# Causal stages: the first unit's key rows on ScalarE's DMA queue, and four PSUM banks in turn for the last unit's pieces

### Which function is being tuned?

```python
def _scale_attention(x, ...):          # once for each of 3 weight sets, D = 128, 16 heads of 8
    q, k, v = proj(Wq, bq), proj(Wk, bk), proj(Wv, bv)
    scores = einsum('bhqd,bhkd->bhqk', q, k) * sqrt(hd)
    w = softmax over the keys up to the query's own        # causal
    out = einsum('bhqk,bhkd->bhqd', w, v).transpose(0, 2, 1, 3).reshape(B, Lp, D)
    return layer_norm(out @ Wo.T + bo, g, beta)
# first causal stage: the three outputs side by side @ Wout.T + bout, layer_norm
...
x = x + attn_a(layernorm(x)); x = x + ffn(layernorm(x))    # x: (2, 1024, 128)
x = x + attn_b(layernorm(x)); x = x + ffn(layernorm(x))
```

### Which lines change?

The first unit's twelve transfers of key rows are issued by ScalarE, one step into the stage, instead of by SyncE behind the query rows. The side pieces of the last unit from its first "weigh" on, which run when no scores are left, take banks 7, 0, 1 and 2 in turn, and each kind of piece waits for a count that lies some pieces back ("behind") instead of for all pieces before it.

```diff
-                side = ps[:, 7, :]
+                late = order["weigh", U - 1, 0]
+                behind = {"weigh": 3, "turn": 1, "leave": 1, "mean": 1, "mean2": 1, "var": 0, "var2": 0, "spread": 1, "spread2": 1, "join": 1}
+                first_of = ("weigh", "turn", "leave", "spread", "spread2")
+
+                def side_of(number):
+
+                    return ps[:, (7, 0, 1, 2)[(number - late) % 4] if number >= late else 7, :]
...
@@ SyncE: stack(u, h)
+                                if u == 0 and a == 1:
+                                    continue
...
@@ TensorE: beside(what, u, x)
                             number = order[what, u, x]
+                            side = side_of(number)
+                            ahead = 0
+                            if number >= late:
+                                ahead = min(x, behind[what]) if what in first_of else behind[what]
+                            if number == late:
+                                pe.wait_ge(s1_free, len(FIRST) * 4 * (u0 + U))
                             if number:
-                                pe.wait_ge(side_free, number)
+                                pe.wait_ge(side_free, number - ahead)
...
@@ ScalarE
+                        def stack_first_keys():
+                            act.wait_ge(part_out[1], 16 * (u0 + 1))
+                            for h in range(2):
+                                if u0:
+                                    act.wait_ge(stack_in[h], 192 * u0)
+                                for n, c in enumerate(COMBO_K):
+                                    r = 64 * h + 8 * n
+                                    act.dma_start(ks[0][r:r + 8, :, :],
+                                                  scratch[0, 1, c, 64 * h:64 * h + 64].rearrange("(h d) n -> d h n", d=HD)).then_inc(stack_in[h], 16)
+
                         for g in STEPS:
+                            if g == -3:
+                                stack_first_keys()
```

### Where does the old version spend its time?

How to read it: one execution, slowest core, us unless ns; L and a number is a source line. 1 busy time by engine, 2 the same in 40 slices (tenths; PEclk the granted TensorE clock), 3 DMA queues, 4 the chain that set the end, 5 groups by cost and what they waited for, 6 DMA issues and landing times. The chain is left out here.

```text
span 5101.7 us, 123489 instructions
## 1 busy us (share of the span) xinstructions
PE 4634.5 (91%) x50168; PEld 2740.3 (54%) x50168; DVE 3759.8 (74%) x5802; ACT 3283.4 (64%) x5283; POOL 2202.9 (43%) x1271
## 2 busy tenths in 40 slices
PE   6999988869999999999999599789999999999997
PEld 2333333336666666666666233256666666666664
DVE  4777777157888888888887287268888887888884
ACT  1666666337777777777777146257777777777774
POOL 1111100036656565665654010066566565656551
PEclk6999999679999999999999679689999999999998
DMA  3221120000000000000000120000000000000000
GB/s 78 41 42 37 28 34 3 2 32 10 10 7 19 2 23 2 15 10 15 10 6 2 41 47 2 31 10 10 2 15 10 15 10 14 11 2 23 2 6 9
DMA packets 70037, 87.82 MB, mean 17 GB/s; under 512 B 22533, under 2 KB 44289, under 8 KB 68865
## 3 DMA queue, kind: packets, MB, share of 16 engines
q1 hardware_dynamic: 69448, 79.56, 6.8%
HBM read 65.11 MB, written 13.63 MB: 15 GB/s over the span
## 5 line engine op out<-in xcount | busy, mean ns | idle before, releaser
L1049 PE MATMUL ps<-l_wqk,l_xa 128*128 128x512 f32 x1536 | 768.8, 624 | 51.5 <-DVE l_rs L1495 40.2
L660 DVE TENSOR_REDUCE a_pm<-ps 128x1 f32<-128x512 f32 (+3 forms) x912 | 561.6, 657 | 203.3 <-PE ps L560 198.3
L1156 PE MATMUL ps<-l_yb,l_mh 128*128 128x256 f32 x3072 | 710.0, 381 | 0.0
L757 ACT ACTIVATE a_pt<-ps 128x512 f32<-128x512 f32 x864 | 475.0, 600 | 327.1 <-PE ps L566 324.7
L1452 POOL TENSOR_TENSOR l_pn<-l_pe,l_rl 128x1024 f32<-128x1024 f32 x192 | 365.6, 1904 | 616.5 <-DVE l_rl L1533 613.6
L1156 PEld LDWEIGHTS ps<-l_yb,l_mh 128*128 128x128 f32 x3072 | 564.6, 190 | 71.5 <-issue 2.4
L1296 ACT ACTIVATE l_sq<-ps 128x1024 f32<-128x1024 f32 x384 | 390.2, 1016 | 317.2 <-PE ps L1049 317.2
L1495 DVE TENSOR_TENSOR l_rs<-ps,l_tab 128x512 f32<-128x512 f32 x768 | 491.1, 681 | 0.0
L1049 PEld LDWEIGHTS ps<-l_wqk,l_xa 128*128 128x128 f32 x1536 | 277.6, 194 | 383.7 <-issue 337.0
L1443 POOL TENSOR_TENSOR l_qkn<-l_rc,l_rn 128x1024 f32<-128x1024 f32 x192 | 386.7, 2014 | 203.0 <-DVE l_rn L1513 203.0
L1435 POOL TENSOR_TENSOR l_rc<-l_rc,l_rs 128x1024 f32<-128x1024 f32 x192 | 451.7, 2353 | 44.1 <-DVE l_rs L1495 44.1
(11 more groups left out here) (222 smaller groups left out, 8806.7 us busy)
## 6 DMA issues: line engine op xcount, KB each, us to landing
l_wqk<-in_lWqkv SPq DMA_DIRECT2D x24, 512.0 KB, 3.6
scratch<-a_parts SPq DMA_DIRECT2D x12, 768.0 KB, 4.2
a_qs<-scratch SPq DMA_DIRECT2D x72, 128.0 KB
a_ks<-scratch SPq DMA_DIRECT2D x72, 128.0 KB
l_wvt<-in_lWvT SPq DMA_DIRECT2D x12, 512.0 KB, 5.1
l_wo<-in_lWo SPq DMA_DIRECT2D x12, 512.0 KB, 6.3
l_w<-in_lW SPq DMA_DIRECT2D x12, 341.0 KB, 2.8
scratch<-b_parts SPq DMA_DIRECT2D x4, 768.0 KB, 4.8
```

The lines of the kernel that those rows point to most:

```text
L660: nc.vector.tensor_reduce(to, src, AX.X, ALU.max).then_inc(s1_free, 1)
L757: nc.scalar.activation(pt[:, K % 3, n - GROUPS[k][0], :], ps[:, 3 + N2 % 3, :], ACT.Exp).then_inc(s2_free, 1)
L1049: last = nc.tensor.matmul(ps[:, x, :], xa[:, u, o:o + P], wqk[:, a * INNER + x * CH:a * INNER + (x + 1) * CH], start=True, stop=True)
L1156: last = nc.tensor.matmul(ps[:, 6, 0:2 * P], mh[:, h, :], yb[:, n % 2, h, :], start=h == 0, stop=h == LH - 1, skip_group_check=True)
```

### What were the times without the change?

| what | value |
|---|---|
| time, median of 3 runs | 5096.99 us (5094.6 to 5105.19) |
| time of the profiled execution | 5103.52 us |
| its span in the profile | 5101.7 us |
| TensorE (PE) busy | 4634.5 us, 91% |
| VectorE (DVE) busy | 3759.8 us, 74% |
| ScalarE (ACT) busy | 3283.4 us, 64% |
| GpSimd (POOL) busy | 2202.9 us, 43% |
| DMA | 87.82 MB, mean 17 GB/s |

### Did it help?

About level: a run takes 0.46% less time than it did.

| what | before | after |
|---|---|---|
| median | 5096.25 us (6 runs, 5094.6 to 5105.19) | 5077.93 us (6 runs, 5068.31 to 5084.15) |
| ratio | 1 | 0.9954, 95% interval 0.9944 to 0.9964 |
| span of the profiled execution | 5101.7 us | 5068.2 us |

The kernel became faster, by 0.46% or some 23 us (18 to 29 by the interval); the two medians by themselves lie 18.3 us apart, at the low end of it. The two traces differ in the places that the diff touches. Elsewhere the largest difference is the first run of layers, some 6 us shorter after, in code that was not changed; single executions of either kernel scatter by more than that, so stretches of the trace are compared here rather than spans.

The account below looks back on a forecast made before the run. The prediction took each causal stage's start and tail, where nothing else runs, to stand in the way of a block's end. About 25 us from tails plus 6 us from starts gave 5066 us, range 5046 to 5081.

Parts of the forecast that it names:

- The tails' term: Tails behind each causal stage's last second pass: four banks let TensorE and VectorE overlap, saving about 25 us in sum.
- A weigh piece: Weigh pieces in the tails: 1.0 us each instead of 1.86, saving 6 us in the first stage, 7 in the second.
- The half-width pieces: In the tails: each falls from 2.92 to about 1.9 us, saving some 9.5 us in stage one, 2 in two.
- The variance pieces: In the tails: they keep their waits, so no saving was counted.
- The term of the start: Start of each causal stage: key rows on a second queue bring the first scores earlier; 6 us counted for both stages.
- two cases: Stage starts: 8 to 10 us saved each if the second queue reaches idle engines or overlaps packets; nothing if engines are shared.
- The way to slower that the prediction named: Stage starts: keys share engines with upper query rows and land 20 us later per stage; 5112 us, slower 0.04.

### Why was the prediction right in its total and wrong in two of its terms?

The forecast was 5066 us with a range of 5046 to 5081; the median was 5077.93 us.

- **Main cause of the gain: the tails, as forecast.** The tail of a stage is what the last unit still has to do when no scores are left: eight weigh pieces (division by the denominators), then transposes, output product and layer norm in pieces of half the width. The prediction said that TensorE and VectorE waited there for each other over one PSUM bank, and that four banks would let them overlap. The trace shows it: VectorE's wait of up to 1.21 us before each weigh piece is gone, and the tails shrank by 26.1 and 11.1 us. With the banks alone, and the key rows where they were, the kernel took 5068.15 us beside 5099.8, ratio 0.994.
- **The tails' term was too small: 25 us forecast, 37.2 measured.** A weigh piece was put at 1.0 us; it took 0.70, VectorE's work alone, and the weigh pieces of both stages saved 16.9 us where 13 were forecast. The half-width pieces were miscounted: the forecast took about ten in the first stage and two in the second, but its own list has seven kinds of two pieces in the first, and the second has two kinds, 18 in all. Each saved about 1 us, as forecast, so they brought 17.8 us and not 11.5. The variance pieces were put at nothing and saved 2.5 us although they gained no overlap: the first of them took 3.33 us to the first spread matmul (990.63 to 993.96) instead of 4.96 (1000.58 to 1005.54), as its matmuls took 1.92 us instead of 3.54.
- **The forecast left out TensorE's clock, which is part of that.** In the changed kernel the granted clock of the first tail is 0.79 on average instead of 0.53. That the clock is a cause by itself was shown by a run of the kernel before with idle TensorE filled with matmuls that nobody reads: its clock was 0.93, its tails 21.2 us shorter with no overlap at all, its ratio 0.9956. The matmuls of a weigh piece took 0.66 us there instead of 1.1, those of a half-width piece mostly 1.13 instead of 2.1. How the 37.2 us divide between clock and overlap stays open, as in the change the overlap is also what keeps TensorE busy. The page "TensorE: Matmul & The Clock Gate" of the Trainium skill says, under what is actually happening, that the throttled clock is the default and activity releases it; the trace agrees, with 0.53 for the waiting TensorE and 0.93 for the filled one.
- **The term of the start had the wrong sign: 6 us of gain forecast, 9 us of loss measured.** The prediction allowed two cases, a gain from idle engines or overlapped packets, or nothing from shared engines, and counted 6 us between them. It named the loss only as an unlikely way to slower. But the shared engines were also given other work: SyncE's queue went on at once with the upper half's query rows, and from 54 to 64 us the two queues got 26.1% and 26.7% of the engines' time, where the keys had 52.8% before. The first scores began 3.8 us later in the first stage, at 70.01 instead of 66.21 us, and 5.2 us later in the second. With the key rows alone moved, the kernel took 5109.06 us beside 5099.8, ratio 1.0018 (1.0008 to 1.0028); with the moved keys and the upper query rows held back until they had landed, the first scores were back at 66.28 us and the ratio was 0.9933.
- The page "DMA: Bandwidth & Descriptors" of the Trainium skill states that SyncE and ScalarE own rings on the same 16 engines ("Queues, rings and completion order"), and that a transfer whose slowest dimension is 8 goes to the lowest-numbered 8 of them ("Why a DMA increments its semaphore by 16 and not by 1"). The trace agrees roughly in the share, 0.53 with one queue and with two, a little over half of the 16; which eight engines they are no run here shows.
- **The way to slower that the prediction named was the one that came**, keys sharing their engines with the upper query rows, but at 4 to 5 us for each stage, not 20. The two streams together reached 110 GB/s, so the keys ran at 55 GB/s: their 0.79 MB take 14 us at that rate and 10 us at the 80 GB/s of before, which is the difference measured.
- **The total.** 37.2 us won and 9.0 us lost make 28.2 us by the traces; the runs say 23 (18 to 29). The forecast of 31 us came near it by luck, because a gain that was too small and a loss taken for a gain partly cancel.

### What carries over to other kernels?

Here a serial tail between two engines cost twice: in the waits, and in TensorE's clock, which was 0.53 in the waiting tail and 0.93 in the filled one; so price an overlap at both clocks before believing the smaller number, and count the pieces it acts on in the trace. Before a transfer is moved to a second queue, ask whether the engines behind the first are idle, and what that queue will send next: here the engines' share stayed at 0.53 with a second queue, and moving the urgent rows only let less urgent ones run beside them. Where a change has two independent parts, build each alone: here the banks were worth 31 us by their ratio and the moved keys cost 9.

### What did the runs show of the hardware that was not expected?

ScalarE's queue issued its first six transfers within some two microseconds of 45.10 us, but none of its packets moved until between 53 and 54 us: from 45 to 50 us only SyncE's queue is in the view, and from 50 to 54 us ScalarE's has 6 packets of 161. By then SyncE's queue had moved 1.56 MB since 40 us, which is the 0.79 MB of the written key parts and 0.77 MB more, just the six transfers of the lower query rows. In the run that held back the upper query rows it was the same. Two queues shared the engines evenly only after that; why not before was not tried. The page "DMA: Bandwidth & Descriptors" of the Trainium skill says that each engine takes packets from its queues in turn ("Queues, rings and completion order"); the trace agrees from 54 us on, with 26.1% and 26.7%. In the 8 us ahead of it ScalarE's queue got no turn; whether its packets were ready by then no view shows.

Two streams at once moved 110 GB/s in the same 53% of the engines' time in which one moved 80 to 82. In this case the two also wrote different halves of the partitions; whether the second queue or the second half did it was not separated.
